# Column and row sums in groups of up to 1472 columns over three banks, with GpSimd adding the last 448 columns

**Trace summary.** The page is one execution under the profiler, slowest core; times in us unless marked ns, Lnnn a source line. Parts: engine busy times, 40 slices in busy tenths (PEclk is TensorE's granted clock), DMA queues, the critical chain, the costliest instruction groups (busy, mean ns, idle before and its releaser), DMA issues. The chain is left out here.

```text
span 436.8 us, 9072 instructions; the slowest of 8 cores (434.6 to 436.8 us)
## 1 busy us (share of the span) xinstructions
PE 375.5 (86%) x3695; PEld 188.9 (43%) x3695; DVE 372.1 (85%) x459; ACT 318.3 (73%) x572; POOL 89.9 (21%) x94
## 2 busy tenths in 40 slices
PE   6779999886778768889999999989999999998883
PEld 3557667573134433344333333433233333444360
DVE  5978999583899979998999999988899999984743
ACT  1576665575999879997888877767888887667631
POOL 1384433274400000000001230330002130451000
PEclk9999999997999867996999999999999999999986
DMA  6000000011000000000000000000000000000003
GB/s 193 0 4 2 4 3 2 2 39 39 0 1 2 0 0 3 2 0 2 0 2 2 2 0 2 2 3 2 2 0 2 2 0 2 2 2 2 0 3 74
DMA packets 3071, 4.34 MB, mean 10 GB/s; under 512 B 1123, under 2 KB 2005, under 8 KB 3030
## 3 DMA queue, kind: packets, MB, share of 16 engines
q1 hardware_dynamic: 2342, 2.81, 2.4%
q10 hardware_dynamic: 688, 0.96, 0.9%
HBM read 2.11 MB, written 0.82 MB: 7 GB/s over the span
## 5 line engine op out<-in xcount | busy, mean ns | idle before, releaser
L1388 DVE SCALAR_TENSOR_TENSOR b_wid<-b_prob 128x3136 f16<-128x3136 f32 (+1 forms) x50 | 173.5, 3495 | 9.0 <-ACT b_prob L1268 8.4
L1268 ACT ACTIVATE b_prob<-b_ps_p 128x784 f32<-128x784 f32 x138 | 108.7, 828 | 27.9 <-PE b_ps_p L1051 27.8
L1051 PE MATMUL b_ps_p<-right,left 128*128 128x392 f16 (+7 forms) x413 | 104.4, 352 | 19.4 <-ACT b_prob L1268 7.9
L1007 DVE TENSOR_TENSOR b_e_sum<-b_wid,b_e_sum 128x704 f32<-128x704 f32 (+11 forms) x98 | 82.4, 882 | 11.5 <-ACT b_wid L1260 6.9
L1051 PEld LDWEIGHTS b_ps_p<-right,left 128*128 128x128 f16 (+1 forms) x413 | 32.9, 105 | 74.4 <-ACT b_prob L1268 29.9
L1260 ACT ACTIVATE b_wid<-b_ps_p 128x704 f32<-128x704 f32 (+9 forms) x65 | 55.3, 927 | 1.5 <-PE b_ps_p L1051 0.9
L1051 PE MATMUL b_ps_r<-right,left 128*128 128x392 f16 (+9 forms) x137 | 37.7, 358 | 7.8 <-ACT b_wid L1260 5.4
L1110 PE MATMUL b_ps_y<-b_prob,u 128*32 128x512 f32 (+5 forms) x400 | 41.1, 507 | 0.0
L1110 PE MATMUL b_ps_r<-b_prob,u 128*32 128x512 f32 (+5 forms) x400 | 40.7, 499 | 0.0
L1268 ACT ACTIVATE b_prob<-b_ps_r 128x784 f32<-128x784 f32 (+1 forms) x34 | 28.1, 828 | 9.3 <-PE b_ps_r L1051 9.3
L1498 POOL TENSOR_TENSOR b_z_sum<-b_z_sum,b_z_new 128x160 f32<-128x160 f32 (+1 forms) x10 | 32.2, 3221 | 0.8
(11 more groups left out here) (299 smaller groups left out, 590.8 us busy)
## 6 DMA issues: line engine op xcount, KB each, us to landing
a_x_cm<-x SPq DMA_DIRECT2D x1, 784.0 KB, 5.4
w_sb<-w SPq DMA_DIRECT2D x2, 256.0 KB
t<-a_x_tile SPq DMA_DIRECT2D x8, 64.0 KB, 2.0
pack<-c_pack ACTq DMA_DIRECT2D x1, 408.0 KB, 7.9
t<-a_x_tile SPq DMA_DIRECT2D x8, 32.0 KB, 1.8
out<-d_o_all SPq DMA_DIRECT2D x1, 256.0 KB, 3.2
out<-d_o_all ACTq DMA_DIRECT2D x1, 256.0 KB, 4.3
pack<-c_pack SPq DMA_DIRECT2D x1, 161.0 KB
```

Source lines behind the costliest of these rows:

```text
L1007: eng.tensor_tensor(total, new, total, ALU.add).then_inc(added, 1)
L1051: end = pe.matmul(out[:, a, :], left[i][:, t * 128:t * 128 + m], right[i][:, n0 + a * h:n0 + (a + 1) * h], start=True, stop=True)
L1268: act.activation(prob[n % P_BUFS][0:m, c * GR:(c + 1) * GR].rearrange("p (a n) -> p a n", a=2), ring[ring_of(JOB["p", n, c])][0:m, :, 0:CH ...
L1388: dve.scalar_tensor_tensor(wid[n % W_BUFS][0:m], p, PSCALE * C1 / C2, p, ALU.add, ALU.mult, accum_out=w_sum[0:m, n:n + 1]).then_inc(w_done, 1)
```

**Old kernel.**

- time, median of 3 runs: 439.46 us (439.05 to 441.23)
- the profiled execution: its time, its span: 438.64 us, 436.8 us
- spans of the 8 cores: 434.6 to 436.8 us, granted clock 0.952 to 0.970
- busy: TensorE, VectorE, ScalarE, GpSimd: 375.5, 372.1, 318.3, 89.9 us
- exponentials of the sums (L1260), first start to last start: 106.4 to 196.1 us
- VectorE's adds of the sums (L1007), first start to last start: 110.5 to 200.8 us, 82.4 us busy
- first widening of the probability stage (L1388): 201.1 us
- GpSimd's subtraction of 784 columns in the first stage (L287): 1.50 us each, 15 of them

**Task.**

```python
xn = x / jnp.maximum(jnp.linalg.norm(x, axis=-1, keepdims=True), 1e-12)
sim = jnp.einsum('bnd,bmd->bnm', xn, xn) / TEMP          # TEMP = 0.5, 3136 x 3136 for an image
sim = jax.nn.softmax(sim, axis=-1)
sim = sim + jax.nn.softmax(sim, axis=-2)
x_neg = jnp.einsum('bnm,bmd->bnd', sim, x)
y = x - SCALE * x_neg
```

**Modification.** A group of sums may have up to 1472 columns and lies in three neighbouring banks of one tensor of six banks; two groups are in flight. There are now 40 groups and 36 adds for an image, with 40,000 columns of exponentials and 33,856 added columns as before. The last group of each of tiles 1 to 19 is added in two parts: VectorE adds all but its last 448 columns, GpSimd adds these 448 (19 adds and 8,512 columns for an image). A ring buffer is free when both have read it; VectorE waits for GpSimd once for each image, at tile 20. A buffer of the ring holds up to 1472 columns, the lag of the column sums goes from 10 groups to 7, and the place of the "r" job moves from group 12 to group 9 of the second image.

```diff
@@ -825,7 +825,7 @@
 NP = TILES * 128
 
 
-S_WIDE = 960
+S_WIDE = 1472
 S_GROUPS = []
 for _t in range(TILES):
     _w = N - 128 * _t
@@ -833,15 +833,18 @@
     _edges = [128 * _t + -(-_w * _k // _n // 64) * 64 for _k in range(_n)] + [N]
     S_GROUPS += [(_t, _k, _edges[_k], _edges[_k + 1] - _edges[_k]) for _k in range(_n)]
 NS = len(S_GROUPS)
-S_COLS = max(k for _, k, _, _ in S_GROUPS) + 1
+S_COLS = 4
 
 ADDS = [s for s in range(NS) if 0 < S_GROUPS[s][0] < TILES - 1]
 RING = 8
 EARLY = sum(t == 0 for t, _, _, _ in S_GROUPS)
-COL_LAG, COL_SHARE = 10, 3
+S_BANKS = 3
+COL_BANK, COL_AT = 2, S_WIDE - 2 * 512
+COL_LAG, COL_SHARE = 7, 3
 COL_END, COL_OUT = 5, 7
-R_AT = 12
+R_AT = 9
 UNREAD_FROM = 8
+LAST_COLS, SHARED_TO = 448, 20
 P_BUFS, W_BUFS, Z_SETS = 3, 8, 4
 
 
@@ -865,8 +868,19 @@
     return (j - SECOND) % 2 if j < LATE_RING else (0, 1, 3)[(j - LATE_RING) % 3]
 
 
+def banks_of(j):
+
+    kind, a, s = JOBS[j]
+    if kind == "s":
+        first = S_BANKS * ((a * NS + s) % 2)
+        return range(first, first + S_BANKS)
+    return range(2 * ring_of(j), 2 * ring_of(j) + 2)
+
+
 def before_in_ring(j):
-    return max((k for k in range(j) if ring_of(k) == ring_of(j)), default=None)
+
+    mine = set(banks_of(j))
+    return max((k for k in range(j) if mine & set(banks_of(k))), default=None)
 
 
 def later_columns(s):
@@ -874,6 +888,17 @@
     t, _, c0, w = S_GROUPS[s]
     lo = max(c0, 128 * (t + 1))
     return lo, c0 + w - lo
+
+
+def shared_columns(s):
+
+    t, _, c0, w = S_GROUPS[s]
+    return min(LAST_COLS, N - 128 * (t + 1)) if 0 < t < SHARED_TO and c0 + w == N else 0
+
+
+def last_adds(k):
+
+    return sum(shared_columns(ADDS[m % len(ADDS)]) > 0 for m in range(k))
 
 
 def adds_before(i, tile):
@@ -958,8 +983,8 @@
         x4 = sb("b_x4", [128, IMAGES, COLS4])
         scale4 = [sb(f"b_scale{i}", [128, COLS4]) for i in range(IMAGES)]
 
-        ps_p = [ctx.enter_context(nc.psum_tensor(f"b_ps_p{i}", [128, 2, BANK], F32)) for i in range(2)]
-        ps_r = ctx.enter_context(nc.psum_tensor("b_ps_r", [128, 2, BANK], F32))
+        six = ctx.enter_context(nc.psum_tensor("b_ps_six", [128, 2 * S_BANKS, BANK], F32))
+        ps_p, ps_r = [six[:, 0:2], six[:, 2:4]], six[:, 4:6]
         ps_y = ctx.enter_context(nc.psum_tensor("b_ps_y", [128, 2, BANK], F32))
 
         ring = [ps_p[0], ps_p[1], ps_r, ps_y]
@@ -969,12 +994,11 @@
         z_col_ps = [ps_y[:, 1, Z_AT:Z_AT + 1], ps_y[:, 1, Z_AT:Z_AT + 1]]
         cen_ps, var_ps, ps_g = [ps_p[0], ps_y], [ps_p[1], ps_r], ps_p[1]
 
-        COL_RING = 0
-        col_ps = [ps_y[:, 1, CH:CH + TILES], ps_p[0][:, 1, S_WIDE // 2:S_WIDE // 2 + TILES]]
+        col_ps = [ps_y[:, 1, CH:CH + TILES], six[:, COL_BANK, COL_AT:COL_AT + TILES]]
 
         const, r_st = sem("b_const"), sem("b_r_st")
         job_mm, job_out = sem("b_job_mm"), sem("b_job_out")
-        added = sem("b_added")
+        added, added_last = sem("b_added"), sem("b_added_last")
         col_mm, col_ev, rc, rs_done, ln_done, rp = sem("b_col_mm"), sem("b_col_ev"), sem("b_rc"), sem("b_rs"), sem("b_ln"), sem("b_rp")
         w_done, c_done, over_done, z_done = sem("b_w"), sem("b_c"), sem("b_over"), sem("b_z_done")
         zs_each, zs_done = sem("b_zs_each"), sem("b_zs_done")
@@ -991,20 +1015,35 @@
 
             return JOB[job] + 1
 
-        def in_banks(bank, m, w):
-
-            return bank[0:m, 0:1, 0:w] if w <= BANK else bank[0:m, :, 0:w // 2]
+        def group_bank(j, m, w):
+
+            first = banks_of(j)[0]
+            return six[0:m, first:first + S_BANKS, :].rearrange("p a n -> p (a n)")[:, 0:w]
 
         def add_later(eng, i, s):
 
             t, _, c0, _ = S_GROUPS[s]
             lo, w = later_columns(s)
+            w -= shared_columns(s)
             k = i * len(ADDS) + ADDS.index(s)
             new, total = e[k % RING][:, lo - c0:lo - c0 + w], e_sum[i][:, lo:lo + w]
             eng.wait_ge(job_out, job_done("s", i, s))
             if adds_before(i, t) > 0:
                 eng.wait_ge(added, adds_before(i, t))
+            if t == SHARED_TO:
+                eng.wait_ge(added_last, (i + 1) * (SHARED_TO - 1))
             eng.tensor_tensor(total, new, total, ALU.add).then_inc(added, 1)
+
+        def add_last(eng, i, s):
+
+            t, _, c0, _ = S_GROUPS[s]
+            w = shared_columns(s)
+            k = i * len(ADDS) + ADDS.index(s)
+            new, total = e[k % RING][:, N - w - c0:N - c0], e_sum[i][:, N - w:N]
+            eng.wait_ge(job_out, job_done("s", i, s))
+            if last_adds(k):
+                eng.wait_ge(added_last, last_adds(k))
+            eng.tensor_tensor(total, new, total, ALU.add).then_inc(added_last, 1)
 
         def add_sums(eng, i):
 
@@ -1046,10 +1085,19 @@
             def similar(out, i, t, n0, w):
 
                 m = rows_of(t)
-                for a in range(out.shape[1]):
-                    h = w // out.shape[1]
+                for a in range(2):
+                    h = w // 2
                     end = pe.matmul(out[:, a, :], left[i][:, t * 128:t * 128 + m],
                                     right[i][:, n0 + a * h:n0 + (a + 1) * h], start=True, stop=True)
+                return end
+
+            def similar_group(j, i, t, n0, w):
+
+                m = rows_of(t)
+                out = group_bank(j, m, w)
+                for c0 in range(0, w, BANK):
+                    c1 = min(c0 + BANK, w)
+                    end = pe.matmul(out[:, c0:c1], left[i][:, t * 128:t * 128 + m], right[i][:, n0 + c0:n0 + c1], start=True, stop=True)
                 return end
 
             def free_ring(j):
@@ -1062,11 +1110,11 @@
             def run(j):
 
                 kind, a, b = JOBS[j]
-                bank = ring[ring_of(j)]
+                bank = None if kind == "s" else ring[ring_of(j)]
                 free_ring(j)
                 if kind == "s":
                     t, _, c0, w = S_GROUPS[b]
-                    similar(in_banks(bank, rows_of(t), w), a, t, c0, w).then_inc(job_mm, 1)
+                    similar_group(j, a, t, c0, w).then_inc(job_mm, 1)
                     if t >= UNREAD_FROM:
                         pe.matmul(ps_y[:, 0, 0:256], left[a][:, 0:128], right[a][:, 0:256], start=True, stop=True)
                 elif kind == "p":
@@ -1176,7 +1224,7 @@
             behind, summed = summed, 1
             for j in range(JOB["s", 1, 0], len(JOBS)):
                 kind, n, c = JOBS[j]
-                if SECOND > j and ring_of(j) == COL_RING and summed < TILES and kind != "r":
+                if SECOND > j and COL_BANK in banks_of(j) and summed < TILES and kind != "r":
 
                     free_ring(j)
                     for _ in range(TILES if kind == "p" and n >= COL_END else COL_SHARE):
@@ -1255,9 +1303,10 @@
                     at = i * len(ADDS) + ADDS.index(s)
                     if at >= RING:
                         act.wait_ge(added, at - RING + 1)
+                        if last_adds(at - RING + 1):
+                            act.wait_ge(added_last, last_adds(at - RING + 1))
                     out = e[at % RING][0:m, 0:w]
-                src = in_banks(ring[ring_of(JOB["s", i, s])], m, w)
-                act.activation(out.rearrange("p (a n) -> p a n", a=src.shape[1]), src, ACT.Exp, scale=2 / XSCALE ** 2,
+                act.activation(out, group_bank(JOB["s", i, s], m, w), ACT.Exp, scale=2 / XSCALE ** 2,
                                accum_out=sums[0:m, i, t, k:k + 1]).then_inc(job_out, 1)
 
             def probabilities(n, c):
@@ -1324,7 +1373,7 @@
                 if h:
                     act.activation(gate[LASTQ, WIDE + w:], ps_g[LASTQ, h, w:w + TAIL], ACT.Identity, bias=gate_b[LASTQ]).then_inc(l_ev, 1)
 
-            col_out = min(j for j in range(len(JOBS)) if ring_of(j) == COL_RING and j > JOB["p", COL_OUT, 0] and JOBS[j][0] == "p"
+            col_out = min(j for j in range(len(JOBS)) if COL_BANK in banks_of(j) and j > JOB["p", COL_OUT, 0] and JOBS[j][0] == "p"
                           and before_in_ring(j) >= JOB["p", COL_OUT, 0])
             act.wait_ge(const, 4)
             for j, (kind, a, b) in enumerate(JOBS):
@@ -1478,6 +1527,10 @@
                 for q in range(QUADS):
                     pool.tensor_copy(gate_w[q * C:(q + 1) * C, i, q * EG + i * E:q * EG + (i + 1) * E], gate_wt[q * C:(q + 1) * C]).then_inc(tail_const, 1)
             pool.wait_ge(tail_const, TAIL_CONST)
+            for i in range(IMAGES):
+                for s in ADDS:
+                    if shared_columns(s):
+                        add_last(pool, i, s)
             pool.wait_ge(aff_done, 1)
             for i in range(IMAGES):
                 end = pool.tensor_scalar(t4[:, i], t4[:, i], affine[:, 1:2], None, ALU.add)
```

**Estimate beforehand.** ScalarE and VectorE together bound the stage of sums. VectorE's 32 - 17.7 - 4 = +10 us, less about 2 us in idle time and 2 in deeper lag, leaves 6 us at the end: 445.5 us, range 435 to 452.

**After the run.** Slower: a run takes 4.8% more time than it did.

The changed kernel took 460.37 us (459.66 to 461.01), the kernel before 439.78 us: a ratio of 1.0482, 95% interval 1.0457 to 1.0507. It is slower by 20.6 us, in the direction forecast but far outside the range of 435 to 452 us.

The account below looks back on a forecast made before the run.

Parts of the forecast that it names:

- The waiting on VectorE: Stage of sums: VectorE waits 32 us for 38 GpSimd adds, about 0.85 us each, when both read two SBUF operands.
- The sum on VectorE: Stage of sums: 32 us of waiting less 17.7 us of columns given away and 4 us of fewer adds, +10 us.
- the 26 adds fewer: VectorE in the stage of sums: 26 adds fewer at 0.16 us fixed cost each save 4 us.
- What reaches the end: Of VectorE's +10 us in the stage of sums, 6 us reach the kernel's end.
- VectorE's idle time: Stage of sums: about 2 us of VectorE's extra 10 us fill time in which it was idle.
- a deeper lag behind ScalarE: Stage of sums: the larger ring lets VectorE fall further behind ScalarE, taking about 2 more us.
- the 4 us of ScalarE: Stage of sums: 28 fewer exponentials at 0.15 us fixed save ScalarE about 4 us, the wide groups' most.
- two groups in flight: Two groups instead of three cost under 1 us at full clock, a little more at the low one.
- The rival of the forecast: Adds mostly overlap, ScalarE alone bounds the stage of sums, its 4 us arrive: about 435.5 us; chance of faster 0.34.

**Why the direction was right and the size wrong.**

**The main cause.** GpSimd's adds take the time of VectorE's. With every add left on VectorE, and all else of the change in place, the kernel took 443.2 us instead of 460.4; with GpSimd's share alone added to the narrow groups it took 458.3 us. With the change, VectorE's adds of the sums are busy 93.2 us instead of 82.4, although a quarter of the columns has left them: an add of 1216 columns lasts 2.17 us instead of 1.42. Where GpSimd read one operand instead of two and wrote to a scratch tile, at the same places and for longer (1.72 us each instead of 1.47), VectorE's adds were busy 69.5 us and the kernel took 443.6 us in its one run. So it is neither GpSimd's slowness nor its semaphores, but what its two-operand adds do to the VectorE instruction that runs at the same time.

The Trainium skill, "SBUF — State Buffer", section "Who interferes with whom", says that a VectorE instruction with two SBUF inputs contends with a GpSimd instruction that reads SBUF. The traces agree in both cases, with very different sizes: 0.80 us for each of GpSimd's 38 two-operand adds, and 0.17 us in the mean (6.6 us in all) for each of its 38 one-operand operations.

**The waiting on VectorE: right in its size, its rule too narrow, in part by luck.** The prediction took 0.85 us for an add of 448 columns, 32 us for 38, between a widening of the probability stage that took 3.74 us instead of 3.42 beside a GpSimd add of 160 columns and a GpSimd subtraction of 784 columns that lasted 1.50 us. In the run with every add on VectorE the adds were busy 80.6 us; less 17,024 columns at 1.04 ns that is 62.9 us, and the changed kernel had 93.2: 30 us, 0.80 us each. The sum on VectorE was forecast as +10 us and came to +10.8 us (82.4 to 93.2). Two things in this are luck. The 0.32 us were a delay of VectorE and the 1.50 us the length of a GpSimd operation, so the 0.85 us lie between two different quantities. And the 26 adds fewer were forecast to save 4 us, but the adds were busy 82.4 us before and 80.6 us with every add on VectorE: 1.8 us. That is offset by the 30 us of waiting instead of 32.

The prediction also said that the two engines wait for each other when both read two operands. On VectorE's side two operands were not needed. In the changed kernel a one-operand operation of 25 columns (L1061) began during an add of GpSimd and took 1.11 us, where it took 0.17 us before (L1022). The first two rows are the kernel before, the other four the changed kernel, both on core 0:

```profile
159.60 0.20 DVE L1012 TENSOR_TENSOR b_r<-b_sums 128x50 f32<-128x50 f32 x1
...
162.17 0.17 DVE L1022 TENSOR_SCALAR b_r_val<-b_r 128x25 f32<-128x25 f32 x1
```

```profile
166.90 1.13 POOL L1046 TENSOR_TENSOR b_e_sum<-b_wid,b_e_sum 128x448 f32<-128x448 f32 x1 [11.45 <-ACT b_wid L1309]
166.93 1.17 DVE L1051 TENSOR_TENSOR b_r<-b_sums 128x50 f32<-128x50 f32 x1
...
170.32 1.46 POOL L1046 TENSOR_TENSOR b_e_sum<-b_wid,b_e_sum 128x448 f32<-128x448 f32 x1 [2.29 <-ACT b_wid L1309]
170.71 1.11 DVE L1061 TENSOR_SCALAR b_r_val<-b_r 128x25 f32<-128x25 f32 x1
```

**What reaches the end: wrong, the step that failed.** The prediction let 4 of the 10 us be absorbed, 2 in VectorE's idle time and 2 in a deeper lag behind ScalarE, so that 6 us reached the end. It was 20.6 us. Nothing was absorbed, and more was added. Measured on core 0 of both kernels, the stage went from 96.1 to 112.9 us, +16.8:

- VectorE's adds busy: 82.4 to 93.0 us, +10.6.
- VectorE idle for ScalarE after its first add: 1.9 to 5.2 us, +3.3. This idle time was to shrink. It grew by 2.2 us at the change of image, where three exponentials go straight into the sums and give VectorE nothing to add, and by 1.1 us some 12 us later. Not all of it is GpSimd's doing: with every add on VectorE, on a core whose clock was back at 1.00, it was already 3.6 us.
- Two small operations of the row sums, 0.20 and 0.17 us before, took 1.17 and 1.11 us, +1.9: they are the ones shown above, beside adds of GpSimd.
- The start and the end of the stage: about +1.

VectorE's lag behind ScalarE did deepen within an image: on core 0 a VectorE add began up to 9 us after the end of its exponential, up to about 5 us in the kernel before. But it was gone again where it had to help, at the end of the stage: the last exponential that VectorE has to add (192 columns) began 3.2 us before that add in the changed kernel (217.17 and 220.34 us) and 5.4 us before it in the kernel before (195.40 and 200.79 us), each on the slowest core. Here are TensorE and ScalarE near the end of the first image (timeline of the changed kernel; the bracket is the idle time and what ended it):

```profile
153.35 0.51 PE L1136 MATMUL b_ps_y<-b_ones,b_e_sum 128*128 128x1 f32 x2 [1.75 <-DVE b_e_sum L1035]
153.51 0.32 PEld L1100 LDWEIGHTS b_ps_six<-right,left 128*128 128x128 f16 x2
153.72 0.64 PE L1100 MATMUL b_ps_six<-right,left 128*128 128x512 f16 x2
...
154.40 0.65 ACT L1309 ACTIVATE b_wid<-b_ps_six 128x576 f32<-128x576 f32 x1 [1.51 <-PE b_ps_six L1100]
```

TensorE's queue is in order: it waits for VectorE's add before a column sum, the next group's matmul stands behind it, and ScalarE behind that. But this is only one of the ways. With the column sums 10 groups behind instead of 7 that wait was gone, and the kernel still took 458.3 us. The likely rest, argued from the kernel and not shown by a run: when VectorE sets the pace, a ring of 8 buffers lets ScalarE only 8 groups ahead, and the last buffers of an image hold little work (448, 320, 192 and 64 columns).

**After the stage: not foreseen.** Another 2 to 4 us went in the widenings (187.6 to 191.1 us in the median of the cores). About half of this goes with TensorE's granted clock. The changed kernel's widenings took 191.1 to 191.4 us on the five cores whose clock was 0.81 to 0.85 in the 10 us from the first widening on, and 189.3 to 189.4 us on the three at 1.00. In the kernel before, seven cores at 1.00 took 187.3 to 187.6 us and one at 0.89 took 189.7. Here are the last stretches of core 5 in the changed kernel (columns: stretch, its length, busy time of PE, PEld, DVE, ACT, POOL, granted clock, DMA share, GB/s):

```profile
200.00:210.00 10.00, 4.89 (x31) 2.71 (x28) 9.59 (x7) 7.90 (x16) 8.74 (x7) 0.97 0.00 0
210.00:220.00 10.00, 8.04 (x31) 4.80 (x32) 7.99 (x11) 4.74 (x12) 7.58 (x4) 0.50 0.00 0
220.00:230.00 10.00, 9.50 (x65) 3.56 (x67) 7.04 (x5) 6.61 (x9) 0.00 (x0) 0.84 0.01 2
```

TensorE, held up by the sums, was busy 4.89 us of 10; its clock then stood at 0.50 at the end of the stage and at 0.84 behind it, where VectorE was busy only 7.04 us. In the kernel before, the same core had a clock of 1.00 and VectorE 9.49 us in the 10 us that hold its first widening. That the waiting brought the clock down is argued from the rows; no run took it away. The other half, the 1.8 us that cores at 1.00 lost too, stays open; with every add on VectorE, at a clock of 1.00, the widenings took 188.5 to 189.0 us, so a part of it comes without GpSimd.

**The wide groups: the 4 us of ScalarE never came.** They were named as the most that the groups can bring, and two groups in flight as costing under 1 us at full clock. With every add on VectorE the kernel lost 4.7 us in place of a gain (443.2 against 438.5 us). ScalarE's work did shrink, by 2.8 us in the whole kernel (318.3 to 315.5), and waiting took its place. The stage took 96.3 us on a core whose clock was back at 1.00 (2.4 GHz) from 170 us on, against 96.1 before in the median of the cores, and 100.1 us on a core where it stood at 0.50 (1.2 GHz) from 170 to 190 us. So no core gained in the stage, and the one at the low clock lost 4 us; there ScalarE waited 16.0 us for TensorE before its exponentials, 7.3 us in the kernel before. Which part of this is the two groups in flight and which the lag was not tried.

**The other side.** The rival of the forecast, adds that mostly overlap, at 435.5 us, did not occur: 30 us of GpSimd's 55.8 us of adds fell on VectorE as waiting, more than the 17.7 us of adding that VectorE gave away.

**What to carry to other kernels.**

Before work goes from VectorE to GpSimd, count what GpSimd reads: here each of its two-operand adds held up the VectorE instruction beside it, and 448 columns that cost VectorE 0.47 us cost it 0.80 us when given away. A delay of an engine that sets the pace is absorbed by a buffer only if the engine ahead can really get ahead; look at the ends of the stage, where rings hold the smallest pieces, before counting on it. And a stage in which TensorE waits more may leave the next one a lower clock, so a local loss can come out larger at the end; here up to 2 us went with it.

**What the hardware showed that was not expected.**

- The engines did not share: a VectorE add that met a GpSimd add of 448 columns was longer by 0.75 to 0.79 us at 1152, 1216 and 1280 columns and by 0.94 us at 576 columns, while GpSimd's adds took 1.13 us at the least and 2.03 us at the most.
- The one-operand operation of 448 columns took GpSimd 1.33 us at the least and 2.47 us at the most, 1.72 us in the mean, longer than the two-operand add. Beside it VectorE's adds were still 6.6 us longer in total (62.9 worked out, 69.5 measured), most of the lengthened ones by 0.35 us.
- Operations of VectorE on 25 or 50 columns, 0.17 to 0.20 us alone, took over 1.1 us beside a GpSimd add, also the one that reads a single operand (0.17 to 1.11 us, on all eight cores). So a small operation in the middle of a chain can cost six times its time.
